# The last four q tiles of a split-precision attention kernel as pairs of 64-row products spread over two groups

## What was changed

Each of the two q tiles of a pair of heads is no longer made alone in its group. In the first of the two groups, rows 0 to 63 of the weights and of xn go into the bank of the first tile and rows 64 to 127 into the bank of the second, in alternation, 24 products of 64 rows; in the second group the banks swap rows, which completes both tiles. Both are then evacuated in the second group. The products of both groups keep the count of 12 steps each. In the even units of the four groups (10, 12, 18, 20) the maxima are taken by 512 columns, one head at a time, and each exponential waits for its own head's maximum.

```diff
@@ -63,6 +63,8 @@
 }
 for _n, _tile in enumerate(QK_ORDER[7:]):
     FILL[4 + _n] = ([_tile], [])
+ROW_PAIRS = {5: (("Q", 2, 0), ("Q", 2, 1)), 9: (("Q", 3, 0), ("Q", 3, 1))}
+assert all([FILL[duo][0][0], FILL[duo + 1][0][0]] == list(tiles) for duo, tiles in ROW_PAIRS.items())
 FILL[13] = ([("W", 0), ("W", 1)], [])
 EARLY_H = {14: [(0, (0, 1))], 15: [(0, (2,)), (1, (0, 1))]}
 
@@ -92,6 +94,14 @@
 BANK = dict(BANK_USERS)
 
 
+HEAD_BY_HEAD = [2 * duo + 2 * turn for duo in ROW_PAIRS for turn in range(2)]
+
+
+def maxima_until(k, h):
+
+    return k + h + sum(n < k for n in HEAD_BY_HEAD) if k in HEAD_BY_HEAD else k + sum(n < k for n in HEAD_BY_HEAD)
+
+
 def bank_user_before(user):
     n = [t for t, _ in BANK_USERS].index(user)
     earlier = [t for t, bank in BANK_USERS[:n] if bank == BANK[user]]
@@ -100,6 +110,10 @@
 
 def tiles_of(kind, duo, place):
 
+    if kind == "QK" and duo in ROW_PAIRS:
+        return []
+    if kind == "QK" and duo - 1 in ROW_PAIRS:
+        return list(ROW_PAIRS[duo - 1])
     return [t for t in FILL.get(duo, ([], []))[place] if (t[0] == "V") == (kind == "V") and t[0] != "W"]
 
 
@@ -450,6 +464,23 @@
                 if CH - 1 in chunks and 2 in passes:
                     mm.then_inc(ready[tile_count(t)[0]], 1)
 
+            def row_pair(tiles, turn):
+
+                pair = tiles[0][1]
+                if turn == 0:
+                    for t in tiles:
+                        pe.wait_ge(*left_bank(bank_user_before(t)))
+                    pe.wait_ge(qk_split, 2 * pair + 1)
+                steps = [(c, a, m) for c in range(CH) for a, m in SPLITS]
+                for at, (c, a, m) in enumerate(steps):
+                    for h in range(2):
+                        t = tiles[h ^ turn]
+                        rows = slice(HD * h, HD * (h + 1))
+                        mm = pe.matmul(tile_ps[BANK[t]], wqk[pair][rows, a, c, 0:P], xn[rows, m, c, cols(t[2])],
+                                       start=(turn == 0 and at == 0), stop=(turn == 1 and at == len(steps) - 1))
+                if turn == 1:
+                    mm.then_inc(ready["QK"], 2)
+
             def scores(k):
                 pair, s = k // SC, k % SC
                 if s % 4 == 0 and k > 0:
@@ -572,6 +603,10 @@
 
                         fill_tile(t, WHOLE, (0, 1))
                         fill_tile(t, WHOLE, (2,))
+                    elif duo in ROW_PAIRS:
+                        row_pair(ROW_PAIRS[duo], 0)
+                    elif duo - 1 in ROW_PAIRS:
+                        row_pair(ROW_PAIRS[duo - 1], 1)
                     else:
                         fill_tile(t, WHOLE)
                 for j, chunks in EARLY_H.get(duo, ()):
@@ -852,7 +887,7 @@
             qk_tile(PROLOGUE[3])
 
             def exponentials(k, half, h):
-                act.wait_ge(max_ready[half], k + 1)
+                act.wait_ge(max_ready[half], maxima_until(k, h) + 1)
                 if k >= DEEP:
 
                     act.wait_ge(pv_done, k - DEEP + 1)
@@ -1012,12 +1047,17 @@
 
             def maximum(k, half):
                 dve.wait_ge(scores_ready[half], k + 1)
+                if k in HEAD_BY_HEAD:
+                    for h in range(2):
+                        nc.vector.tensor_reduce(neg_max[:, k % DEEP, half, h:h + 1], s_ps[half][:, cols(h)], AX_X, ALU.max, negate=True)\
+                            .then_inc(max_ready[half], 1)
+                    return
                 nc.vector.tensor_reduce(neg_max[:, k % DEEP, half, :], s_ps[half][:, :].rearrange("p (h n) -> p h n", h=2), AX_X,
                                         ALU.max, negate=True).then_inc(max_ready[half], 1)
 
             def joint_maximum(k):
-                dve.wait_ge(max_ready[0], k + 1)
-                dve.wait_ge(max_ready[1], k + 1)
+                dve.wait_ge(max_ready[0], maxima_until(k, 1) + 1)
+                dve.wait_ge(max_ready[1], maxima_until(k, 1) + 1)
                 at = k % DEEP
                 nc.vector.tensor_tensor(joint_max[:, at, :], neg_max[:, at, 0, :], neg_max[:, at, 1, :], ALU.min).then_inc(max_joined, 1)
 
```

## What the kernel has to compute

```python
# x: (8, 512, 32, 32); per image 512 channels x 1024 positions, 8 heads of 64 channels
xn  = group_norm(x)                              # 32 groups
q, k, v = w_qkv @ xn + b_qkv                     # each 512 x 1024, head by head
w   = softmax(q^T k / sqrt(64))                  # 1024 x 1024 for each head
x   = x + w_proj @ (w v) + b_proj
t   = tokens(x)                                  # layer 1: 1024 tokens x 512
t   = t + linear_attention(layer_norm(t))        # softmax over the tokens of k
t   = t + (layer_norm(t) @ dequant_nf4(qidx, scales).T) @ W.T
```

## The kernel as it stood

| | before |
|---|---|
| median of 3 runs | 363.21 us (362.58 to 363.32) |
| profiled execution, its own time | 362.68 us |
| its span, slowest core (all cores) | 360.8 us (359.6 to 360.8) |
| TensorE busy | 344.1 us (95%) |
| VectorE, ScalarE, GpSimd busy | 267.2, 176.5, 170.0 us |
| maxima, 128x1024, x64 | 76.4 us busy, 1216 ns each |
| exponentials, 128x512, x128 | 86.2 us busy, 686 ns each |
| granted TensorE clock, mean by core | 0.998 to 1.0 |

### One profiled run, no edit

One profiled execution on the slowest core, in us unless ns is written; L12 is line 12 of the kernel. 1 busy time (PEld: TensorE's weight loads), 2 busy tenths in 40 slices (PEclk: granted clock), 3 DMA queues, 4 the chain that ended last, 5 costly groups with the idle time before them and its releaser, 6 DMA issues.

```text
span 360.8 us, 5212 instructions; the slowest of 8 cores (359.6 to 360.8 us)
## 1 busy us (share of the span) xinstructions
PE 344.1 (95%) x1762; PEld 233.5 (65%) x1762; DVE 267.2 (74%) x409; ACT 176.5 (49%) x423; POOL 170.0 (47%) x296
## 2 busy tenths in 40 slices
PE   0999999999999999999999999999899999999996
PEld 0976666575455555555344477788787778878775
DVE  2777666677798877777987499779975375489886
ACT  1677555544687668666766835503352431124210
POOL 0024244664776667686444424859550500057450
PEclk9999999999999999999999999999999999999999
DMA  6957000000006000000710032000020000000033
GB/s 185 261 197 236 1 2 0 1 2 0 2 1 233 3 0 1 3 0 3 232 58 3 2 123 112 0 0 0 2 94 25 2 1 0 2 0 0 2 116 116
DMA packets 5209, 18.18 MB, mean 50 GB/s; under 512 B 960, under 2 KB 1472, under 8 KB 4288
## 3 DMA queue, kind: packets, MB, share of 16 engines
q1 hardware_dynamic: 5184, 17.86, 15.3%
HBM read 15.76 MB, written 2.10 MB: 49 GB/s over the span
## 4 chain that ended last, share of the span: by engine, by line
PE 68%; DVE 10%; issue 7%; ACT 6%; POOL 4%; DMA 2%; SPq 1%; DVEq 0%; ACTq 0%; POOLq 0%
PE fill L411 14%; PE pv_ps L411 12%; PE scores L468 12%; PE scores L411 11%; PE pv_ps L481 8%; PE fill L481 8%; POOL total L1573 3%; DMA raw_qk<-in_w_qk 2%; DVE neg_max L1015 2%; ACT probs L860 2%; DVE centred_t L1200 1%; DVE ke L1232 1%; ACT xn L821 1%; PE pv_ps L643 1%; ACT centred_t L903 1%
## 5 line engine op out<-in xcount | busy, mean ns | idle before, releaser
L860 ACT ACTIVATE probs<-scores,neg_max 128x512 f32<-128x512 f32 x128 | 86.2, 686 | 55.2 <-DVE neg_max L1015 55.0
L1015 DVE TENSOR_REDUCE neg_max<-scores 128x2 f32<-128x1024 f32 x64 | 76.4, 1216 | 25.7 <-PE scores L468 25.7
L468 PE MATMUL scores<-qq,kk 64*128 64x512 f32 x384 | 54.2, 410 | 1.8 <-ACT probs L860 1.7
L468 PEld LDWEIGHTS scores<-qq,kk 64*128 64x128 f32 x384 | 33.3, 184 | 27.6 <-issue 13.2
L411 PE MATMUL pv_ps<-xn,wqk 128*128 128x512 f32 x120 | 31.3, 396 | 0.0
L481 PE MATMUL pv_ps<-probs,vs 128*64 128x512 f32 x128 | 30.1, 601 | 0.8 <-POOL vs L1506 0.7
L481 PE MATMUL fill<-probs,vs 128*64 128x512 f32 x128 | 29.8, 600 | 0.1
L1480 POOL TENSOR_TENSOR max_shift<-joint_max,neg_max 128x4 f32<-128x4 f32 x32 | 10.3, 323 | 37.9 <-DVE joint_max L1022 37.9
L1573 POOL TENSOR_TENSOR total<-tok 128x512 f32<-128x512 f32 x4 | 6.9, 1720 | 41.7 <-DVE tok L1378 28.8
L411 PEld LDWEIGHTS pv_ps<-xn,wqk 128*128 128x128 f32 x120 | 22.2, 188 | 6.7 <-issue 2.2
L860 ACT ACTIVATION_READ_ACCUMULATOR probs<-scores,neg_max 128x1 f32 x128 | 25.9, 202 | 0.0
(11 more groups left out here) (194 smaller groups left out, 651.1 us busy)
## 6 DMA issues: line engine op xcount, KB each, us to landing
x_in<-in_x SPq DMA_DIRECT2D x4, 512.0 KB, 7.7
raw_qk<-in_w_qk SPq DMA_DIRECT2D x4, 512.0 KB, 17.3
wkv_raw<-in_w_kv SPq DMA_DIRECT2D x1, 2048.0 KB, 9.2
x_res<-in_x SPq DMA_DIRECT2D x4, 512.0 KB, 6.5
out<-tok SPq DMA_DIRECT2D x7, 256.0 KB, 2.4
raw_v<-in_w_v SPq DMA_DIRECT2D x1, 1024.0 KB, 12.6
raw_p<-in_w_proj SPq DMA_DIRECT2D x1, 1024.0 KB, 7.1
nf_q<-in_qidx SPq DMA_DIRECT2D x1, 1024.0 KB, 9.4
```

The source lines that it names most:

```text
L468: mm = pe.matmul(s_ps[half][:, cols(h)], kk[rows, pair % 2, a, s * P:(s + 1) * P], qq[rows, pair % 2, m, cols(half)], start=(n == 0), stop ...
L860: nc.scalar.activation(probs[at][:, h, cols(half)], s_ps[half][:, cols(h)], ACT.Exp, bias=neg_max[:, at, half, h:h + 1], accum_out=row_sum ...
L1015: nc.vector.tensor_reduce(neg_max[:, k % DEEP, half, :], s_ps[half][:, :].rearrange("p (h n) -> p h n", h=2), AX_X, ALU.max, negate=True). ...
```

## Measured

Run time went down by 0.56%.

The kernel takes 361.22 us (median), the kernel before, measured beside it, 363.11 us. The ratio is 0.9944, with a 95% interval of 0.9931 to 0.9957: 2.0 us less, between 1.6 and 2.5 us.

A forecast was written before the change was run, and what follows sets the result against it. TensorE was taken to bound the four groups: 1.40 + 2.80 + 1.59 = 5.79 us each, 0.34 us less, 1.4 us over four, less 0.1 us for crumbs. Predicted 361.9 us, between 361.3 and 362.8 us.

The forecast's parts named there:

- What bounds the kernel there: In the four groups TensorE goes from scores through q tile and scores to value products without a gap, 6.13 us.
- The product work: In the q tile fill, twelve 64-row pairs take 12 x 0.233 = 2.80 us; twelve full products were put at 2.76 us.
- The term that was mis-sized: Between 64-row and 128-row blocks on TensorE, each change of shape costs 0.19 us; two go per group, saving 0.34 us net.
- The forecast's paces: Inside TensorE blocks: 0.233 us per pair of 64-row products, 0.230 us per 128-row product, from differences for three more.
- small losses: Across the kernel, 0.1 us was taken off the gain for crumbs.
- The maxima: At the second score bank, whole maxima stall TensorE nearly 0.1 us; 512-column maxima start exponentials about 0.6 us earlier, removing it.
- VectorE: Evacuating two q tiles in one group adds about 0.7 us, perhaps delaying one maximum some 0.2 us; TensorE's slack absorbs it.
- The rival: In the fill, every new operand costs, not shape: pairs at 0.265 us, 3.18 us, kernel 364.1 us; slower given 0.07.

## Looking back

### Why the mechanism was right and the gain too small in the forecast

**The main cause.** The change makes the kernel 2.0 us faster (ratio 0.9944, 0.9931 to 0.9957) because in four groups the q tile's products now have the 64-row shape of the scores on both sides, so two changes of shape per group are gone. Each of them costs TensorE 0.22 us. With one 128-row product put back in the middle of each group, at equal product work, the kernel took 363.06 us, no faster than the kernel before, 362.97 us beside it (ratio 1.0001), and the fill 3.16 instead of 2.72 us; with two such products it took 364.58 us and the fill 3.59 us. Eight changes of shape at 0.22 us are 1.76 us, and the trace shows 1.81 us less in the four groups (24.52 to 22.71 us).

**What bounds the kernel there.** The forecast said that TensorE does, without a gap. That held: earlier exponentials alone (maxima by 512 columns, the q tiles in 128-row products) gave 362.77 us beside 362.97 us, ratio 0.9996 (0.9986 to 1.0005), nothing that can be measured.

**The product work.** The forecast said that twelve pairs of 64-row products cost as much as twelve 128-row ones, up to 0.04 us (12 x 0.233 against 12 x 0.230 us). They cost the same: 2.72 us for twelve pairs with no change of shape beside them, against 2.95 us less one change of shape of 0.22 us, which is 2.73 us.

**The term that was mis-sized.** The forecast took 0.19 us for a change of shape, 0.04 us of extra product time, and so 0.34 us for a group; measured were 0.22 us, none, and 0.45 us. It subtracted products at 0.233 and 0.230 us each from the length of a block and charged only the rest to the change of shape. The step from one product to the next is shorter than that: in the fill before the change the steps are 0.344, then 0.233, 0.233, 0.230, and from then on 0.227 us, and in the row pairs they settle at 0.227 us too. The forecast's paces came from places with slower steps, pairs close behind a change of shape (0.22 to 0.24 us) and a block of the output projection (0.224 to 0.236 us up to its ninth product); why that block is slower is not known. So a part of the price of a change of shape was counted as product time that would stay. It also put the whole price at the end of a block (1.40, 2.80 and 1.59 us), while a part of it falls on the second product of the next one (1.50, 2.72 and 1.46 us in group 5). Two changes of shape at 0.22 us and no extra product time give 0.44 us per group, 1.8 us in all, where the forecast summed 1.4 us and then took 0.1 us off for small losses that did not come.

**The maxima.** The forecast said that whole maxima would stall TensorE by nearly 0.1 us per group and that maxima by 512 columns remove it. The second half held; the stall was put far too small. With the row pairs and whole maxima the kernel took 362.36 us (ratio 0.9986), and the odd scores of group 5 took 1.80 instead of 1.46 us, 0.34 us more. The forecast compared the end of the last exponential (4.96 us behind the start of the even scores) with the time at which the products want the bank (4.90 us). Both times were right, 4.97 and 4.89 us in group 5, 0.08 us apart. Three steps behind them were missing. ScalarE reads out the row sums of the exponential by an instruction of its own, which ends 0.09 us later (102.47 against 102.39) and is the one that raises the semaphore; the first product starts another 0.05 us later (102.53); and the next pair is 0.11 us late. That is 0.33 of the 0.34 us. With maxima by 512 columns the row sums of group 5 are read out by 101.94, 0.37 us before TensorE comes to the second half of the odd scores (102.31). So most of the gain needs both parts of the change: maxima alone nothing, row pairs alone about 0.5 us (24.52 to 24.02 us over the four groups), both 1.8 us.

**VectorE.** The forecast feared that evacuating two q tiles in one group might delay a maximum by some 0.2 us. It did not: in group 6 they take 1.40 us together (114.37 to 115.77), the next step of the weights' decoding ends at 116.52, and VectorE then idles 0.41 us until the scores of group 7 are there at 116.93. Four maxima of 512 columns take 2.48 us against 2.36 us for two of 1024.

**The rival** of the forecast, that every new operand and not the shape costs the 0.19 us, so that the kernel would take 364.1 us, fell: the kernel takes 361.22 us, and a row pair takes 0.227 us (2.72 us for twelve), not 0.265 us.

### What to carry to other kernels

On a bound TensorE, order or re-cut products so that neighbours have the same array shape: a contraction of 128 rows can be made as two 64-row halves side by side, into two banks, at no extra product time, if two such outputs are there to be made together. Count the changes of shape and price each by a block's start-to-start time with and without one, not by what is left of a short block. And when TensorE gets faster, look at the next wait at once: here a score bank came free 0.3 us before it was wanted (5.06 against 5.35 us behind the start of the even scores, group 5 before the change); with row pairs and whole maxima it came 0.17 us too late (5.06 against 4.89 us), and 1.3 of 1.8 us were gone.

### What the runs showed of the hardware

Most of the price of a change of shape falls in two steps: the first product comes about 0.10 us late (a step of 0.32 us instead of 0.23 us), and its weight load starts only with it instead of 0.23 us ahead; the second product is again about 0.11 us late (0.33 to 0.34 us). The same second delay follows a plain wait: with whole maxima the step behind the wait is 0.339 us. So it is not bound to the shape; it would fit a TensorE that has run empty, but no run tells this apart from other reasons. The Trainium skill, page "TensorEngine Tiling (Array Packing)", section Key Properties, says that changing the tiling mode drains TensorE, while different tiles can load and multiply in parallel. This trace fits that: 0.35 to 0.37 us without a weight load between scores, 128-row fill and value products, and no such stop inside a block of scores or fill or between two blocks of 64-row products, where the two loads of a pair, 184 ns each, start 3 to 10 ns apart.

In the 128-row block before the change the weight loads take 188 ns each and yet the products follow each other every 0.227 us; the load for the product at 148.48 starts at 148.25, with the product before it. So loads of the whole array do run behind products of the whole array. The Trainium skill, page "TensorE: Matmul & The Clock Gate", section The mechanism, says in its list of what overlaps that loads overlap running products only when the row group differs, though it names a background weight buffer ahead of that; here the measurement decides for the overlap.

A single 128-row product between pairs costs no less than a whole block: 0.44 us for its two changes of shape, as much as a group lost by its twelve-product fill before (0.45 us).
